# Four transformer layers on one core: values of 16 heads made in three items instead of two, the order of work in a batch re-dealt, a wait on normalized context cut in thirds

### What does this kernel compute?

```python
# L1 / L2, per batch: 16 heads
q, k, v = heads(x @ Wq + bq), heads(ctx @ Wk + bk), heads(ctx @ Wv + bv)
attn = softmax(q @ k.T / sqrt(8) + mask)
x = x + (attn @ v) @ Wo + bo
...
# L3, per batch: 8 heads
z = layer_norm(ctx)
k = l2norm(heads(concat(z, latents) @ Wk)); v = heads(concat(z, latents) @ Wv)
out = softmax(l2norm(q) @ k.T * 8, masked) @ v
```

### Which lines change?

Three things are changed.

1. In the 16-head attention the values of a batch are three items of four tiles, one bank each, instead of one of eight tiles (two banks) and one of four. A batch now has 20 items. `load_context` waits for the third of them instead of the second; `values` waits for them at tiles 0, 4 and 8 instead of 0 and 8.
2. The order of items: values 0, 1, 2 stand in steps 0, 1, 2, each alternating with a `rows` item; `sums` goes from step 5 to step 3; rows 2 to 7 move one to two steps behind; `turn` goes from step 11 to step 10, on TensorE directly behind keys 0 and ahead of the second score half. On VectorE a `turn` is emptied ahead of the keys of its step (`for_vector`), though TensorE makes keys 0 first.
3. In the latents attention `z_made` counts once for each third of four tiles, and each group of `turn_context` waits for its own third. SP's wait is rewritten to the same point as before (`b * NG`).

```diff
@@ attention_16_heads
     step_items = [
-        [('rows', 1, 2)],
-        [('rows', 1, 3), ('values', 1, 0)],
-        [('rows', 1, 4)],
-        [('rows', 1, 5), ('values', 1, 1)],
-        [('rows', 1, 6)],
-        [('sums', -1, 0), ('rows', 1, 7)],
+        [('values', 1, 0)],
+        [('rows', 1, 2), ('values', 1, 1)],
+        [('rows', 1, 3), ('values', 1, 2)],
+        [('sums', -1, 0), ('rows', 1, 4)],
+        [('rows', 1, 5), ('rows', 1, 6)],
+        [('rows', 1, 7)],
         [('rows', 1, 8)],
         [('rows', 1, 9), ('spread', -1, 0)],
         [('rows', 1, 10)],
         [('rows', 1, 11)],
-        [('keys', 3, 0)],
-        [('turn', 1, 0), ('keys', 3, 1)],
+        [('keys', 3, 0), ('turn', 1, 0)],
+        [('keys', 3, 1)],
     ]
-    MIDDLE = [1, 1, 1, 1, 1, 0, 1, 1, 1, 1, 1, 1]
+    MIDDLE = [0, 1, 1, 0, 1, 0, 1, 1, 1, 1, 2, 0]
...
+    def for_vector(items):
+        return sorted(items, key=lambda item: item[0] != "turn") if ("turn" in [item[0] for item in items]) else items
...
-                sp.wait_ge(products, made[("values", b - 2, 1)])
+                sp.wait_ge(products, made[("values", b - 2, 2)])
...
-            for t in (range(8), range(8, KT))[n]:
-                mm = nc.tensor.matmul(s.ps[0:KP, bank(item) + t // 4 % 2, t % 4 * D:(t % 4 + 1) * D],
+            for t in range(4 * n, 4 * n + 4):
+                mm = nc.tensor.matmul(s.ps[0:KP, bank(item), t % 4 * D:(t % 4 + 1) * D],
...
-                if t % 8 == 0:
-                    pe.wait_ge(scratch_act, by_act[("values", b, t // 8)])
+                if t % 4 == 0:
+                    pe.wait_ge(scratch_act, by_act[("values", b, t // 4)])
...
@@ attention_latents
-                sp.wait_ge(z_made, b)
+                sp.wait_ge(z_made, b * NG)
...
-                if g == 0:
-                    pe.wait_ge(z_made, b + 1)
+                pe.wait_ge(z_made, b * NG + g + 1)
...
-                ins.then_inc(z_made, 1)
+                    if t % 4 == 3:
+                        ins.then_inc(z_made, 1)
```

More of the change, by code:

```diff
@@ L1092, in of_batch @@
         return [(kind, b + ahead, n) for kind, ahead, n in items if 0 <= b + ahead < B]
-    beside_norm = [("keys", 0, n) for n in range(2)] + [("values", 0, n) for n in range(2)]
+    beside_norm = [("keys", 0, n) for n in range(2)] + [("values", 0, n) for n in range(3)]
     prologue = [("keys", 1, n) for n in range(2)] + [("rows", 0, n) for n in range(ROWS)] + [("turn", 0, 0)]
@@ L1104, in attention_16_heads @@
     by_dve, by_act = {}, {}
-    for item in scratch:
+    def for_vector(items):
+        return sorted(items, key=lambda item: item[0] != "turn") if ("turn" in [item[0] for item in items]) else items
+    emptied = beside_norm + prologue
+    for b in range(B):
+        emptied += of_batch(b, before_scores)
+        for t in range(KT):
+            emptied += for_vector(of_batch(b, items_of(b, t)))
+    emptied += [("sums", B - 1, 0), ("spread", B - 1, 0)]
+    for item in emptied:
         if item[0] == "values":
@@ L1297, in take_values @@
             act.wait_ge(products, made[item])
[L1298 to L1301, removed]
+            nc.scalar.activation(v[b % 2][:, 4 * n:4 * n + 4, :, 0:DK],
+                                 s.ps[0:KP, bank(item), :].rearrange("p (t h d) -> p t h d", t=4, h=H16),
                                  ACT.Copy).then_inc(scratch_act, 1)
@@ L1401, in tensor_after_spread @@
                 if c == NCH - 1:
-                    values_product(pe, ("values", 0, 0))
-                    values_product(pe, ("values", 0, 1))
+                    for n in range(3):
+                        values_product(pe, ("values", 0, n))
                     for k in range(1, NCH):
@@ L1411, in scalar_after_root @@
                 take_keys(act, ("keys", 0, 1))
-                for n in range(2):
+                for n in range(3):
                     take_values(act, ("values", 0, n))
@@ L1719, in _ @@
                 for t in range(KT):
-                    for item in of_batch(b, items_of(b, t)):
+                    for item in for_vector(of_batch(b, items_of(b, t))):
                         empty(item)
```

### Where does the old version spend its time?

How to read it: one execution, slowest core, us unless ns; L and a number is a source line. 1 busy time by engine, 2 the same in 40 slices (tenths; PEclk the granted TensorE clock), 3 DMA queues, 4 the chain that set the end, 5 groups by cost and what they waited for, 6 DMA issues and landing times. The chain is left out here.

```text
span 3679.6 us, 99446 instructions
## 1 busy us (share of the span) xinstructions
PE 3329.9 (90%) x41766; PEld 2456.0 (67%) x41766; DVE 2451.6 (67%) x3654; ACT 2088.4 (57%) x3894; POOL 1155.6 (31%) x1132
## 2 busy tenths in 40 slices
PE   7887999999999679999999994689999999999989
PEld 5665777777777557777777772456666666666654
DVE  4845666666663456666666646578888888888851
ACT  3521556566664225655655654477777777777733
POOL 2022221222220432122121200145555646555530
PEclk9987999999999779999999997799999999999989
DMA  6834656556552345554555510100000000000000
GB/s 192 231 94 133 166 161 172 149 160 176 156 158 50 102 112 136 134 140 113 135 121 126 132 43 0 32 26 18 26 18 26 18 26 18 26 25 18 18 18 10
DMA packets 134871, 332.44 MB, mean 90 GB/s; under 512 B 56357, under 2 KB 79853, under 8 KB 134419
## 3 DMA queue, kind: packets, MB, share of 16 engines
q1 hardware_dynamic: 131295, 319.65, 33.3%
q0 software_dynamic: 3136, 6.46, 0.5%
HBM read 162.70 MB, written 15.40 MB: 48 GB/s over the span
## 5 line engine op out<-in xcount | busy, mean ns | idle before, releaser
L2297 POOL TENSOR_TENSOR l_S<-l_S,l_shift 125x448 f32<-125x448 f32 (+1 forms) x416 | 461.2, 1152 | 281.9 <-ACT l_shift L2529 279.4
L1644 ACT ACTIVATE L2a_probs<-ps 125x448 f32<-125x448 f32 x768 | 380.4, 544 | 223.0 <-PE ps L1566 207.9
L1644 ACT ACTIVATE L1a_probs<-ps 125x448 f32<-125x448 f32 x768 | 380.5, 544 | 217.6 <-PE ps L1566 202.2
L1659 DVE TENSOR_REDUCE L2a_chunk_max<-ps 112x1 f32<-112x1000 f32 x256 | 302.3, 1197 | 135.1 <-PE ps L1512 134.7
L1659 DVE TENSOR_REDUCE L1a_chunk_max<-ps 112x1 f32<-112x1000 f32 x256 | 301.7, 1196 | 127.1 <-PE ps L1512 126.4
L2407 PE MATMUL ps<-l_S,l_z 125*128 125x448 f32 x768 | 343.3, 544 | 0.0
L2510 ACT ACTIVATE ctx_stats<-ps 125x512 f32<-125x512 f32 (+1 forms) x416 | 247.9, 596 | 152.8 <-PE ps L2355 143.7
L2574 DVE TENSOR_REDUCE l_norms<-ctx_stats 125x8 f32<-125x512 f32 (+1 forms) x416 | 268.2, 675 | 78.4 <-ACT ctx_stats L2510 78.4
L1566 PE MATMUL ps<-L2a_queries,L2a_keys 98*125 98x224 f32 x1536 | 291.0, 295 | 18.5 <-DMA L2a_queries<-L2a_max_lo 16.9
L1254 POOL TENSOR_TENSOR L2a_k_lo<-L2a_k_full,L2a_k_hi 128x1000 fp32r<-128x1000 f32 (+1 forms) x62 | 111.1, 1792 | 606.1 <-ACT L2a_k_hi L1291 603.8
L2600 DVE SCALAR_TENSOR_TENSOR l_S<-ps,l_neg_cols,l_inv_norms 125x448 f32<-125x448 f32 x384 | 255.4, 678 | 69.1 <-PE ps L2376 68.6
(11 more groups left out here) (494 smaller groups left out, 7059.6 us busy)
## 6 DMA issues: line engine op xcount, KB each, us to landing
L1a_keys<-L1a_k_hi SPq DMA_DIRECT2D x248, 187.5 KB, 3.7
L2a_keys<-L2a_k_hi SPq DMA_DIRECT2D x248, 187.5 KB, 3.8
L1a_ctx_T<-in_ctx_T SPq DMA_DIRECT2D x32, 750.0 KB, 6.1
L2a_ctx_T<-in_ctx_T SPq DMA_DIRECT2D x32, 750.0 KB, 6.5
xn<-valid_rows SPq DMA_DIRECT2D x31, 750.0 KB, 7.6
L1a_keys<-L1a_k_lo SPq DMA_DIRECT2D x124, 187.5 KB, 4.2
L2a_keys<-L2a_k_lo SPq DMA_DIRECT2D x124, 187.5 KB, 4.2
a_ctx_N<-in_ctx_N SPq DMA_DIRECT2D x32, 672.0 KB
```

The lines of the kernel that those rows point to most:

```text
L1644: nc.scalar.activation(probs[t % NPR][:, h * HQ // 2:(h + 1) * HQ // 2], s.ps[0:KP, i % 3, 0:HQ // 2], ACT.Exp).then_inc(probs_made, 1)
L1659: ins = nc.vector.tensor_reduce(chunk_max[:, n, 0:1], product, AX.XY, ALU.max)
L2297: nc.gpsimd.tensor_tensor(S[b % 2][0:r, t, :], S[b % 2][0:r, t, :], shift[0:r, :], ALU.add)\
```

### How long did it take before?

| | us |
|---|---|
| median of 3 runs | 3679.33 (3676.65 to 3679.98) |
| the profiled execution, its own time | 3681.3 |
| its span, first to last instruction | 3679.6 |
| PE busy, of the span | 3329.9 (90%) |
| DVE busy | 2451.6 (67%) |
| ACT busy | 2088.4 (57%) |
| POOL busy | 1155.6 (31%) |
| 16-head attention of L1 and of L2, first to last start of its exponentials (L1644) | 363.0 to 1162.2 and 1381.7 to 2189.7 |
| latents attention of L3, first to last start of its turns of the context (L2333) | 2374.9 to 3492.1 |

### Did it help?

The kernel now needs 2.6% less time.

The changed kernel takes 3580.52 us (median of 3, 3576.62 to 3586.99) where the kernel before takes 3679.33: a ratio of 0.9736, 95% interval 0.9712 to 0.9760, 99 us less. Its profiled execution took 3576.62 us, its span is 3574.9.

| stretch | before | after | difference |
|---|---|---|---|
| start to the first L1 exponentials | 363.0 | 357.1 | -5.9 |
| 16-head stage L1 | 799.7 | 771.7 | -28.0 |
| 16-head stage L2 | 808.5 | 766.4 | -42.1 |
| latents attention | 1191.2 | 1167.0 | -24.2 |
| what lies between, and the tail | | | -4.5 |

A forecast was written before the change was run, and what follows sets the result against it. PE was taken to bound both the 16-head stage and the latents attention, so only its waits or vain work could be gained. Gains of 49 + 32 + 23 = 104 us off 3679 gave 3575 us, range 3540 to 3630.

The forecast's parts named there:

- part 1: 16-head attention: values in three items and the new item order cut PE's bank waits, 0.85 us a batch, 49 us.
- part 2: 16-head attention: the earlier turn removes PE's wait for the moved maxima, 32 us, range 22 to 40.
- part 3: Latents attention: context normalized in thirds removes most of PE's wait for it, 0.8 us a batch, 23 us.
- the 47.1 us of the earlier trace rows: 16-head attention: four groups of bank waits over 32 batches, 1.47 us each, counted as what PE could gain.
- the replay: 16-head items followed by bank pairs, item k against k - 2, to find remaining stops: 1.3 us a batch.
- the four restarts of 0.08: 16-head attention: a product that was stopped runs 0.08 us longer; four such stops remain in a batch.
- the rival that I gave 0.05: Latents attention: the wait goes over to DVE's scores, two thirds of part 3 are lost, 3590 us; chance 0.05.
- Bank waits only moved: 16-head attention: three ACT items hold PE as long as DVE did, part 1 gives 0, 3624 us; chance 0.08.
- late maxima that move along: 16-head attention: moved maxima are late for a reason moving with them, part 2 gives 0, 3607 us; chance 0.08.
- the context load: 16-head attention: the context's load before keys 0 becomes the bound, half of part 1 goes, 3600 us; chance 0.12.
- the slower chain: 16-head attention: turn, keys 0, rounding, exponentials become one chain, 2.8 us a batch uncovered, 3737 us; chance 0.05.
- The 2.0 us that I took for a small move: Moves of the maxima: nearly constant 2.0 us by the skill's rule, so each would land in time, leaving no gain.

### Why the prediction came out as it did

The forecast was 3575 us with a range of 3540 to 3630, and 3580.5 was measured; 104 us were forecast and 99 found. The terms stand less well than their sum:

| term | forecast | measured | from |
|---|---|---|---|
| part 1, per undisturbed 16-head batch | 0.85 | 0.64 | 24.72 to 24.08 |
| the same, 58 batches | 49 | 37 | |
| part 2 | 32 (22 to 40) | 33, in this pair of profiles | 28.0 + 42.1 - 37 |
| part 3 | 23 | 24; 21; 19 | the stage; 31 batches of 0.69; the run without the thirds |
| stages that are not changed | 0 | 10 | table above |

- **Part 1 was mis-sized, in the step that adds what can go.** I took the 47.1 us of the earlier trace rows as PE's. They are PEld's, whose waits partly lie under products that still run: PE itself was idle only 0.70 us in that batch. Of this 0.37 went, and 0.26 of busy time. PEld's waits fell by (47.1 - 17.0) / 32 = 0.94 us a batch, and the batch by 0.64. The places in the replay were right: rows 4 and rows 8 stop, values no longer do. Its restarts were too few: products pass on after 0.55 us also where there is no wait to see, after a weighing. And the sum has a slip: the stops as listed (0.2, 0.35, 0.4, 0.1, 0.2, 0.05) make the 1.3 us without the four restarts of 0.08 that it names. With them it is 1.62, the gain 0.53 us a batch or 31 us in 58, and the total 3593. The measured 0.64 lies between.
- **Why part 1 works** was only half told. I named the alternation of DVE and ACT. The runs show that the order without the split, and the split without the order, give nothing.
- **Part 2** is right in place: split to first scores takes 4.63 us (forecast 4.6) and the waits are gone. I had the late moves covered; in the changed kernel most are no longer late, 2 of 64. What I also did not see is that the gain differs between executions. I made the sum on a profile in which 22 of 64 moves were late, so the 33 us beside my 32 are in part luck, and they are what is left of the two stages when 37 are taken off for part 1. Beside executions of the kernel before that end near 3645, the same change brings some 65 us. The turn on DVE, and ahead of it the joined maxima, in the changed kernel:

```profile
818.61 0.17 DVE L1676 TENSOR_REDUCE L1a_max_col<-L1a_chunk_max 112x8 f32<-112x16 f32 x1
819.67 0.26 DVE L1685 CAST L1a_max_hi<-ps 8x112 fp32r<-8x112 f32 x1 [0.89 <-PE ps L1529]
819.96 0.26 DVE L1687 TENSOR_TENSOR L1a_max_lo<-ps,L1a_max_hi 8x112 fp32r<-8x112 f32 x1
820.15 1.24 DVE L1328 SCALAR_TENSOR_TENSOR L1a_k_full<-ps,L1a_bias_k,xn 128x1000 f32<-128x1000 f32 x1
```

  The maxima are joined 0.89 us before DVE gets the turned ones, and keys 0 wait for nothing behind the turn. The split ends at 820.22, and the first scores come at 824.85:

```profile
824.85 0.38 PE L1574 MATMUL ps<-L1a_queries,L1a_keys 100*125 100x224 f32 x2
```

- **Part 3** is right, a little high: 0.69 us a batch for 0.8. PE's waits on DVE's scores took 3.4 us of it, the rival that I gave 0.05, at under a quarter of its 15 us.
- **The rivals.** Bank waits only moved, late maxima that move along, the context load and the slower chain: none came. The chain fell even when pressed by 1.0 us. The 2.0 us that I took for a small move (*DMA: Bandwidth & Descriptors* of the Trainium skill, anatomy of one DMA) are given there for a DMA that GpSimd issues; these are issued by SP, and the measurement decides: the last row packet of 42 of the 64 moves mostly ends 1.39 us after the issue, of the other 22 up to 1.2 us later, so the time is not constant.
- **The sum** came near by luck: the 12 us that part 1 lacks were nearly made up by 10 us in stretches that the change does not touch.

### What carries over to other kernels?

Size what can be gained on a bound engine by its own idle time in one undisturbed period, not by the waits of the loads that run ahead of it. Before a sum is built on one profiled execution, see whether its periods are equal: here alternate batches were up to 3.0 us longer, and by the times this part of the loss came and went between executions. Where two pairs of buffers are shared by items of two emptying engines, alternation and item size belong together, and either alone can be worth nothing.

### What did the runs show of the hardware that I had not expected?

In 20 of 22 late moves one packet of 448 bytes ended with a 16 KB instruction packet of the same time, 0.4 to 1.2 us later than usual, and a batch waited for it. With 4.6 us from the maxima to their use instead of 2.6, the moves were waited for only at the first batch of a layer. And a load of 750 KB landed in 4.5 us instead of 6.3 when it was issued some 2 us later, behind the query terms and no longer ahead of them; 1.0 us of that is the shorter issue on SP.
